# Attend stage of a graph layer: two chunks summed in one PSUM bank and fetched in one load, chunks paired across tiles done at the end

**Profile.** One profiled execution on the slowest core, in us unless ns is written; L12 is line 12 of the kernel. 1 busy time (PEld: TensorE's weight loads), 2 busy tenths in 40 slices (PEclk: granted clock), 3 DMA queues, 4 the chain that ended last, 5 costly groups with the idle time before them and its releaser, 6 DMA issues. The chain is left out here.

```text
span 2150.2 us, 37434 instructions
## 1 busy us (share of the span) xinstructions
PE 1453.8 (68%) x6640; PEld 829.1 (39%) x6652; DVE 1465.3 (68%) x4166; ACT 603.6 (28%) x1336; POOL 1070.4 (50%) x1066
## 2 busy tenths in 40 slices
PE   1772676666666738886106888814887878887896
PEld 0331343333333426664104555512343433443453
DVE  4886655454544429998898989996556555655387
ACT  1651444444444400000104665500000000000243
POOL 3002677777777730000004888824777777777000
PEclk9995788888888955555657999966878887877898
DMA  5522888888887549994004777724333333334201
GB/s 116 141 74 76 271 310 301 292 290 300 287 300 270 201 145 341 335 329 147 0 0 150 213 212 213 223 65 138 105 105 104 105 104 105 105 105 99 31 25 36
DMA packets 248937, 363.81 MB, mean 169 GB/s; under 512 B 62423, under 2 KB 192240, under 8 KB 248804
## 3 DMA queue, kind: packets, MB, share of 16 engines
q0 software_dynamic: 53248, 156.99, 21.6%
q1 hardware_dynamic: 145330, 128.38, 19.8%
q10 hardware_dynamic: 50226, 76.90, 12.0%
HBM read 243.85 MB, written 124.89 MB: 171 GB/s over the span
## 5 line engine op out<-in xcount | busy, mean ns | idle before, releaser
L1187 POOL DMA_INDIRECT rows<-exchange_row,exchange_idx x416 | 424.4, 1020 | 160.8 <-issue 115.6
L1873 POOL DMA_INDIRECT neighbours_nbr<-h_rows,src_of x416 | 394.8, 949 | 179.0 <-issue 68.8
L1683 POOL TENSOR_TENSOR attend_msg<-attend_val,scores_or_h 128x512 f32<-128x512 f32 x208 | 213.4, 1058 | 416.7 <-DMA attend_val<-rows 392.0
L1910 PE MATMUL neighbours_nb_ps<-neighbours_nbr,neighbours_oh 128*128 128x272 f32 x832 | 297.5, 475 | 92.1 <-DMA neighbours_nbr<-h_rows,src_of 34.0
L1172 PE MATMUL exchange_psV<-tab,exchange_hot 128*128 x1248 | 317.0, 377 | 0.0
L1096 ACT ACTIVATE exchange_row<-exchange_psV 128x512 f32<-128x512 f32 x416 | 222.7, 604 | 301.4 <-DMA rows<-exchange_row,exchange_idx 198.8
L1962 DVE TENSOR_TENSOR acc<-acc,neighbours_nb_ps 128x272 f32 x416 | 179.0, 430 | 176.3 <-PE neighbours_nb_ps L1910 175.9
L1729 PE MATMUL attend_att_ps<-attend_msg,attend_oh 128*128 128x272 f32 x832 | 219.9, 414 | 47.6 <-DVE acc L1762 28.6
L1910 PEld LDWEIGHTS neighbours_nb_ps<-neighbours_nbr,neighbours_oh 128*128 128x128 f32 x832 | 152.9, 211 | 219.2 <-DVE neighbours_nbr L1948 166.2
L1410 PE MATMUL scores_psQ<-tab,scores_hot 128*128 x1248 | 179.5, 283 | 64.5 <-DVE scores_hot L1420 35.9
L1169 PE MATMUL exchange_psV<-parts,exchange_A6T 111*128 111x256 bf16 x416 | 130.0, 313 | 107.9 <-ACT exchange_row L1096 106.5
(11 more groups left out here) (330 smaller groups left out, 1979.4 us busy)
## 6 DMA issues: line engine op xcount, KB each, us to landing
attend_val<-rows SPq DMA_DIRECT2D x416, 128.0 KB, 2.4
scores_kq<-rows ACTq DMA_DIRECT2D x208, 128.0 KB
scores_kq<-rows SPq DMA_DIRECT2D x208, 128.0 KB, 3.9
scores_hot<-slotT SPq DMA_DIRECT2D x26, 512.0 KB
scores_or_h<-loT ACTq DMA_DIRECT2D x22, 512.0 KB
scores_or_h<-keyT ACTq DMA_DIRECT2D x22, 512.0 KB, 5.1
exchange_hot<-loD ACTq DMA_DIRECT2D x22, 512.0 KB, 6.2
exchange_rec_in<-planes SPq DMA_DIRECT2D x416, 2.0 KB
```

The costliest lines, as they stand in the source:

```text
L1187: pool.indirect_dma_start(out=s.rows, out_offset=bass.IndirectOffsetOnAxis(ap=idx[:, j // G % 4, j % G:j % G + 1], axis=0), in_=row[:, j % ...
L1683: pool.tensor_tensor(msg[:, half, q:q + 2, 0:DIM].rearrange("p g (h d) -> p g h d", h=H), val[:, group, q:q + 2, :].rearrange("p g (h d) - ...
L1873: pool.indirect_dma_start(out=nbr[j % TWO][:, 0:DIM], out_offset=None, in_=s.h_dram, in_offset=bass.IndirectOffsetOnAxis(ap=s.src_of[:, j: ...
L1910: pe.matmul(ps[q % 4][:, 0:LW], oh[:, half, q, :], nbr[half * G + q][:, :], start=True, stop=True).then_inc(summed, 1)
```

**Old kernel.**

- median of 3 runs: 2149.96 us (2149.16 to 2152.19)
- the profiled execution: its own time, its span: 2152.02 us, 2150.2 us
- busy in the span: TensorE, VectorE, GpSimd, ScalarE: 1453.8, 1465.3, 1070.4, 603.6 us
- attend stage: first product starts, last addition ends: 1158.6 us, 1411.3 us
- VectorE busy in 1200 to 1300 us and 1300 to 1400 us: 90.39 us, 92.41 us
- GpSimd busy in the same: 84.76 us, 84.06 us
- TensorE busy in the same, granted clock: 87.24 us, 86.57 us, 1.00
- DMA engines' busy share in the same, rate: 0.73 and 0.71, 216 and 213 GB/s

**Reference program.**

```python
n, e = x.shape[0], edge_index.shape[1]
qkv = x @ Wqkv + bqkv                       # q, k: 16 heads of 8; v: 16 heads of 16
s, t = edge_index[0], edge_index[1]
ke = k[t] + (edge_attr @ Wk_rpe + bk_rpe).reshape(e, H, D)
qe = q[s] * SCALE + (edge_attr @ Wq_rpe + bq_rpe).reshape(e, H, D)
compat = jnp.einsum('ehd,ehd->eh', qe, ke)
attn = _segment_softmax(compat, s, n)       # over the edges of one source node
msg = (v[t] * attn[..., None]).reshape(e, DIM)
out = jax.ops.segment_sum(msg, s, num_segments=n)
```

**Change tried.** Two neighbouring chunks of one tile (an even one and the odd one behind it) are multiplied into the same PSUM bank, as one accumulation, and added to the tile's sum together; the banks go to pairs in turn, sixteen chunks deep. One load fetches 256 rows for both. Where the odd chunk belongs to another tile than the even one, its one-hot is emptied, and that chunk (one per tile at most, 24 places in all) goes through load, weighting, one-hot, product and addition alone after the loop, unrolled, with its number read from a list; unused places take an empty one-hot. The list is made from the chunk counts in the exchange stage. The array of rows in DRAM gets 128 more rows of padding.

```diff
@@ exchange, slots()
                     link(dve.tensor_tensor(ends, ends, s.tot_b[:, :], ALU.subtract))
+                    link(dve.tensor_copy(odd_i[:, 0, :], upto[0:1, :]))
+                    link(dve.tensor_scalar(odd_i[:, 1, :], odd_i[:, 0, :], 1, None, ALU.bitwise_and))
...
+                    link(dve.tensor_copy(s.lone[0][:, :], odd[:, 1, :]))
...
+                    link(dve.tensor_copy(s.lone[1][:, :], odd[:, 2, :]))
@@ attend, sync
-                        for q in range(G):
+                        for q in range(0, G, 2):
                             at = sp.snap(first[group * G + q], min_val=0, max_val=E)
-                            sp.dma_start(val[:, group, q, :], s.rows[bass.ds(at, P), 0:DIM]).then_inc(val_in[group], 16)
+                            sp.dma_start(val[:, group, q:q + 2, :], s.rows[bass.ds(at, 2 * P), 0:DIM]
+                                         .rearrange("(k p) f -> p k f", p=P)).then_inc(val_in[group], 16)
+                chunk = [sp.alloc_register(f"att_lone{q}") for q in range(G)]
+                for group in range(LONE // G):
+                    sp.load(chunk, s.lone[0][0:1, 1 + group * G:1 + (group + 1) * G])
+                    sp.wait_ge(weighted, J + group * G + G)
+                    for q in range(G):
+                        c = sp.snap(chunk[q], min_val=0, max_val=J - 1)
+                        sp.load(first[q:q + 1], s.start_of[0][0:1, bass.ds(c, 1)])
+                        at = sp.snap(first[q], min_val=0, max_val=E)
+                        sp.dma_start(val[:, group, q, :], s.rows[bass.ds(at, P), 0:DIM]).then_inc(val_in[group], 16)
@@ attend, gpsimd, after the loop
+                    pool.wait_ge(val_in[group], J * 2 + 16 * G)
+                    for q in range(G):
+                        c = pool.snap(chunk[q], min_val=0, max_val=J - 1)
+                        pool.wait_ge(summed, J + group * G + q + 1)
+                        pool.tensor_tensor(msg[:, group % 2, q, 0:DIM].rearrange("p (h d) -> p h d", h=H),
+                                           val[:, group, q, :].rearrange("p (h d) -> p h d", h=H),
...
@@ attend, tensor
                             if q % 2 == 0:
-                                pe.wait_ge(even_made, g_half + q // 2 + 1)
+                                pe.wait_ge(even_made, pair + q // 2 + 1)
+                                pe.wait_ge(added, pair + q // 2 + 1)
...
-                            pe.wait_ge(added, g + q + 1)
-                            pe.matmul(ps[q][:, 0:UW], oh[:, half, q, :], msg[:, half, q, :], start=True,
-                                      stop=True).then_inc(summed, 1)
+                            pe.matmul(ps[half * 4 + q // 2][:, 0:UW], oh[:, half, q, :], msg[:, half, q, :], start=(q % 2 == 0),
+                                      stop=(q % 2 == 1)).then_inc(summed, 1)
+                for k in range(LONE):
+                    pe.wait_ge(copied, J + k + 1)
+                    pe.wait_ge(lone_made, k + 1)
+                    pe.wait_ge(weighted, J + k + 1 + FOUR)
+                    pe.wait_ge(added, J // 2 + k + 1)
+                    pe.matmul(ps[k % G][:, 0:UW], oh[:, k // G % 2, k % G, :], msg[:, k // G % 2, k % G, :], start=True,
+                              stop=True).then_inc(summed, 1)
@@ attend, vector
-                dve.tensor_scalar(minus, s.relS[:, 0:J], -1.0, None, ALU.mult).then_inc(negated, 1)
+                dve.tensor_tensor(twin[:, :], tiles[:, :, 0], tiles[:, :, 1], ALU.is_equal).then_inc(zeroed, 1)
...
+                dve.tensor_scalar(by_two(minus)[:, :, 1], twin[:, :], -1.0, 1.0, ALU.mult, ALU.add).then_inc(negated, 1)
...
-                        for q in range(G):
-                            if q % 2 == 0:
-                                onehot(g + G, 1 - half, q)
+                        for q in range(0, G, 2):
+                            onehot(g + G, 1 - half, q)
...
-                            acc = s.acc[q % 2]
+                            acc = s.acc[q // 2 % 2]
                             dve.tensor_tensor(acc[:, bass.ds(t, 1), :], acc[:, bass.ds(t, 1), :],
-                                              ps[q][:, None, 0:UW], ALU.add).then_inc(added, 1)
+                                              ps[half * 4 + q // 2][:, None, 0:UW], ALU.add).then_inc(added, 1)
+                dve.wait_ge(even_made, J // 2 + G // 2)
+                for group in range(LONE // G + 1):
...
+                    for q in range(G):
+                        if group < LONE // G:
...
+                            dve.tensor_scalar(oh[:, group % 2, q, :], s.iota[:, :], s.relS[:, bass.ds(c, 1)], None,
+                                              ALU.is_equal).then_inc(lone_made, 1)
+                        if group:
...
+                            dve.tensor_tensor(acc[:, k + 1, :], acc[:, k + 1, :], ps[k % G][:, 0:UW], ALU.add).then_inc(added, 1)
```

More of the change, by code:

```diff
@@ L141, in _ @@
                 sp.dma_start(s.rows[E:EPAD, :], pad[:, :]).then_inc(pads, 16)
+                sp.dma_start(s.rows[EPAD:EPAD + P, :], pad[:, :]).then_inc(pads, 16)
                 sp.dma_start(s.planes[None, :, E:EPAD], pad_planes[:, :, :]).then_inc(pads, 16)
-                sp.wait_ge(pads, 32)
+                sp.wait_ge(pads, 48)
             @block.gpsimd
@@ L959, in stage_exchange @@
         few = lambda a, dt=F32: words[:, 3 * J + a * NT:3 * J + (a + 1) * NT].bitcast(dt)
+        own = words[0:1, 3 * J + 8 * NT + 2 * P:3 * J + 13 * NT + 2 * P].rearrange("p (a t) -> p a t", a=5)
+        odd, odd_i = own[:, 0:3, :], own[:, 3:5, :].bitcast(I32)
         slotT = words[0:QJ, 3 * J + 8 * NT:3 * J + 8 * NT + 2 * P].bitcast(BF16)
@@ L1284, in slots @@
                     link(dve.tensor_tensor(ends, ends, s.tot_b[:, :], ALU.subtract))
+                    link(dve.tensor_copy(odd_i[:, 0, :], upto[0:1, :]))
+                    link(dve.tensor_scalar(odd_i[:, 1, :], odd_i[:, 0, :], 1, None, ALU.bitwise_and))
+                    link(dve.tensor_copy(odd[:, 0, :], odd_i[:, 1, :]))
+                    link(dve.tensor_scalar(odd[:, 1, :], tiles[0:1, :], 1.0, None, ALU.min))
+                    link(dve.tensor_tensor(odd[:, 0, :], odd[:, 0, :], odd[:, 1, :], ALU.mult))
+                    link(dve.tensor_tensor(odd[:, 1, :], odd[:, 0, :], upto[0:1, :], ALU.mult))
+                    link(dve.tensor_copy(s.lone[0][:, :], odd[:, 1, :]))
+                    link(dve.tensor_scalar(odd[:, 2, :], odd[:, 0, :], -float(J), float(J), ALU.mult, ALU.add))
+                    link(dve.tensor_tensor(odd[:, 2, :], odd[:, 2, :], odd[:, 1, :], ALU.add))
+                    link(dve.tensor_copy(s.lone[1][:, :], odd[:, 2, :]))
                     link(dve.scalar_tensor_tensor(out=node, in0=upto, scalar=float(P), in1=ends, op0=ALU.mult, op1=ALU.subtract))
@@ L1647, in stage_attend @@
 def stage_attend(nc, s):
+    LONE = NT - 1
     with ExitStack() as ctx:
@@ L1655, in stage_attend @@
         off = sb("off", [P, 2, P], F32)
+        twin = sb("twin", [P, J // 2], F32)
+        lone_made = sem("lone_made")
         minus = s.validS
@@ L1679, in _ @@
                         g, half = i + group * G, group % 2
-                        pool.wait_ge(val_in[group], i * 4 + 16 * G)
+                        pool.wait_ge(val_in[group], i * 2 + 8 * G)
                         for q in range(0, G, 2):
@@ L1686, in _ @@
                                                ALU.mult).then_inc(weighted, 2)
+                chunk = [pool.alloc_register(f"att_lone{q}") for q in range(G)]
+                for group in range(LONE // G):
+                    pool.load(chunk, s.lone[0][0:1, 1 + group * G:1 + (group + 1) * G])
+                    pool.wait_ge(val_in[group], J * 2 + 16 * G)
[4 more added lines that the diff above has]
+                                           val[:, group, q, :].rearrange("p (h d) -> p h d", h=H),
+                                           s.score[:, bass.ds(c, 1), :].rearrange("p g h -> p (g h)")[:, :, None]
+                                           .to_broadcast([P, H, DIM // H]), ALU.mult).then_inc(weighted, 1)
             @block.scalar
@@ L1712, in _ @@
                                            scale=-1.0).then_inc(odd_made, 1)
+                chunk = [act.alloc_register(f"att_lone{q}") for q in range(G)]
+                for group in range(LONE // G):
+                    act.load(chunk, s.lone[0][0:1, 1 + group * G:1 + (group + 1) * G])
+                    act.wait_ge(summed, J + group * G + G)
+                    for q in range(G):
+                        c = act.snap(chunk[q], min_val=0, max_val=J - 1)
+                        act.activation(msg[:, group % 2, q, DIM:UW], s.score[:, bass.ds(c, 1), :].rearrange("p g h -> p (g h)"),
+                                       ACT.Copy).then_inc(copied, 1)
             @block.tensor
@@ L1719, in _ @@
                     for group in range(4):
-                        g, half, g_half = i + group * G, group % 2, n * TWO + group * (G // 2)
```

(58 more changed lines are left out.)

**Estimate beforehand.** The prediction took VectorE to bound the attend loop, with GpSimd and TensorE next. Loop -30, lone chunks +21 and small additions +1 summed to -8 us: 2142 us, range 2131 to 2160.

**Outcome.** Change in run time: -0.89%.

The changed kernel takes 2129.73 us (median of 6 runs, 2127.48 to 2134.84) against 2148.87 us for the kernel before in the same runs: 19.1 us less, ratio 0.9911 (95% interval 0.9898 to 0.9924).

A forecast was written before the change was run, and what follows sets the result against it.

The forecast's parts named there:

- VectorE sets the pace: Attend loop: VectorE's one-hots and additions, 260.7 us of partly overlapping work, were said to limit the 252.7 us stage.
- halved issues move the same bytes: Loads of the attend loop: half as many issues carry the same bytes, so no saving was counted for them.
- one addition less per pair: VectorE in the attend loop: one of two additions per pair goes, at 0.39 us per addition.
- A gap of 0.9 us per pass of VectorE, from its own register load and branch: Attend loop: VectorE's 23 idle gaps, 21.2 us in all, were read as its own pass heads, though the view named TensorE.
- GpSimd keeps its pass edges and some of the load waits: 222 us: Attend loop after the change: GpSimd's 214 us plus pass edges and some of 13.9 us load waits; 222 us, 30 less.
- The price of a new pair on VectorE, 0.65 us: Attend loop: a pair with one addition was to cost VectorE about 0.65 us, so VectorE no longer limits.
- 21 us for the lone chunks: After the loop: 24 lone chunks add 16 us of VectorE work and some 5 us more, 21 in all.
- the 5 us inside the term for register loads and the refill of the pipe: Lone chunks after the loop: register loads ahead of each transfer and refilling the pipe add some 5 us.
- The rival of the forecast: GpSimd and TensorE stall one another, loop only to 240 us, tail 30 us: about 2168 us; chance of slower 0.19.
- the 1 us for small additions elsewhere: Small additions for the pair flags and for the lists in the exchange stage were to cost about 1 us.

**Why the prediction was right in direction and wrong in size.**

**The main cause.** Before the change the attend stage went at the speed at which SyncE could issue its loads: 416 issues 0.52 us apart and 3.04 us from the last issue of a pass to the first of the next, 252.4 us in all, in a stage of 252.7 us, without one wait on SyncE. The change halves the issues; that opens the stage, and the loop falls by 39.6 us to 213.1 us, of which the lone chunks (odd chunks of another tile, done alone behind the loop) take 18.7 us back. With the loads alone put back to 128 rows, the changed kernel took 2172.76 us instead of 2129.73: its loop went back up to 245.8 us although its sums were paired, and the lone chunks, whose loads then come later, took 28.0 us. And 1.8 us more at each head of a pass on SyncE (its registers loaded twice) made the kernel before 20.3 us slower.

**"VectorE sets the pace" was the step that failed.** The prediction took it from VectorE's busy time, 260.7 us of overlapping work in 252.7 us, and from its gaps. VectorE was the second limit: when the kernel before got 256-row loads and kept all its additions (it then leaves out the own rows of some odd chunks, with the same amount of work), the loop fell from 252.7 to 238.6 us and the kernel to 2139.35 us, 10.8 us less. Only behind the loads do the paired sums count: with them, and without the lone chunks, the loop was 213.0 us and the kernel 2112.62 us, 26.7 us less again. Paired sums with 128-row loads left the loop at 245.8 us, so neither half gives the 213 us alone. The view of waits showed SyncE's part only in small: GpSimd waited 13.9 us for loads. I take most of the rest of its 38.6 us of waiting to be the same lag, seen through buffers up to 24 chunks deep as waits of other engines for one another; no run separates that.

**The halved issues were put at nothing, since "halved issues move the same bytes".** The bytes did not bind: with half the issues they went at 258 GB/s instead of 216. The issues did. So the direction came out right by luck: the saving that the forecast did count, one addition less per pair, gave with 128-row loads and the lone chunks a kernel 22.7 us slower than the one before.

**"A gap of 0.9 us per pass of VectorE, from its own register load and branch" held.** The view of waits put these gaps down to TensorE, but the register load stands in the records of VectorE's queue, in the kernel before and in the changed one:

```profile
L1751 DVEq TENSOR_LOAD <-tile_of x26: 1097/1100/1141, 1157.7 to 1402.6; - x26
```

```profile
L1812 DVEq TENSOR_LOAD <-tile_of x26: 1096/1101/1136, 1156.3 to 1363.1; - x26
```

It takes 1.10 us at the head of every pass. With 256-row loads alone the gaps came 25 times, 1.0 us each, once per pass, and GpSimd stood with them. In the changed kernel the load takes as long, but from 1200 to 1360 us VectorE works on beside it without a gap. With one addition fewer per pair its queue may get far enough ahead for that; this was not tried.

**"GpSimd keeps its pass edges and some of the load waits: 222 us" was the mis-sized term.** GpSimd kept next to nothing: 3.6 us idle, the loop at 213.1 us, about 208 times 1.02. The load waits that I carried over went with SyncE's lag, which the change removes. This is 9 of the 11 us between the forecast gain of 8 and the measured 19. The price of a new pair on VectorE, 0.65 us, does not follow from the numbers given for it (0.90 less 0.39 is 0.51); in the changed kernel's drain, with GpSimd done, pairs started 0.58 us apart.

**"21 us for the lone chunks" was near.** They took 18.7 us behind the loop. The runs agree within their spread: without them the kernel took 2112.62 us, 17.1 us less than with them. Of the 5 us inside the term for register loads and the refill of the pipe, the trace shows TensorE standing 3.0 us before the first lone product, while VectorE, behind the loop's last addition, loads its registers and makes the first one-hot. The rival of the forecast, GpSimd and TensorE stalling one another and a tail of 30 us, did not come. Of the 1 us for small additions elsewhere nothing can be read: the attend stage starts between 1153.8 and 1160.7 us in the six profiles.

The Trainium skill, "Perfetto Trace Analysis", section "What 'DMA-bound' means", lists the issuing engine's sequencer, solid with DMA slices, as a bound of its own beside the DMA engines. This trace agrees on the bound: SyncE issued through 252.4 us without a wait while the DMA engines were 0.73 and 0.71 busy, and the same bytes in half the issues went at 258 GB/s instead of 216. It does not agree on the sign: the slices were not solid, 0.33 us of each 0.52, and the missing waits gave SyncE away.

**What to carry to other kernels.**

When several engines are each some 84 to 92% busy and wait on one another in turn, look for the one that waits for nobody, and look at queues that issue transfers, which no busy table holds: issues times their distance, plus the heads of the passes, against the length of the stage. Put the limits in order before pricing a change (here 253, 239 and 213 us for SyncE, VectorE and GpSimd), since what a cut on one engine is worth ends at the next. A tail of special cases behind a loop, 18.7 us here, is paid in full, so it has to be set against the step between two limits.

**What the hardware showed beyond that.**

A load of 256 rows holds SyncE's queue hardly longer than one of 128: 373 ns against 333 in the view of the tiles, and issues about 0.57 against 0.52 us apart. Loading 32 registers from SBUF takes SyncE 1.87 us by its own records, and one register 0.27 us, so the time does not grow in step with the number of registers; loading the 32 a second time added 1.79 us to a head. The records are those of the kernel before and of the changed kernel's lone chunks:

```profile
L1666 SPq TENSOR_LOAD <-start_of x13: 1861/1867/1897, 1142.8 to 1378.3; - x13
```

```profile
L1697 SPq TENSOR_LOAD <-start_of x24: 268/274/283, 1352.1 to 1376.8; - x24
```

VectorE's one-hot (fp32 from SBUF to SBUF, with a scalar per partition) takes 0.28 us while GpSimd is idle. While GpSimd multiplies it took mostly 0.40 us in the kernel before and 0.75 us in the changed one, and the difference lies in when it starts. A stretch of the changed kernel's timeline:

```profile
1339.67 5.13 POOL L1710 TENSOR_TENSOR attend_msg<-attend_val,scores_or_h 128x512 f32<-128x512 f32 x5
...
1340.08 0.73 DVE L1805 TENSOR_SCALAR attend_oh<-iota,by_source 128x128 f32<-128x128 f32 x1
1340.74 0.42 DVE L1822 TENSOR_TENSOR acc<-acc,attend_att_ps 128x272 f32 x1
1341.09 0.75 DVE L1805 TENSOR_SCALAR attend_oh<-iota,by_source 128x128 f32<-128x128 f32 x1
1341.75 0.42 DVE L1822 TENSOR_TENSOR acc<-acc,attend_att_ps 128x272 f32 x1
1342.10 0.74 DVE L1805 TENSOR_SCALAR attend_oh<-iota,by_source 128x128 f32<-128x128 f32 x1
```

GpSimd's instructions start at 1339.67, 1340.68, 1341.70 and 1342.72; the one-hots end at 1340.81, 1341.84 and 1342.84, each 0.12 to 0.14 us behind a change of GpSimd's instruction. In the kernel before, GpSimd's instructions start at 1300.05 and 1301.06, and one-hots of 0.40 us end at 1300.17 and 1301.19, again 0.12 to 0.13 us behind. GpSimd itself keeps its 1.02 us. The additions, with one operand in PSUM, keep their 0.42 us. The Trainium skill, "SBUF — State Buffer", section "Who interferes with whom", says that such a VectorE instruction can need a port that it shares with GpSimd, and that whoever comes second is blocked for the whole instruction of the other; the trace agrees for VectorE, 0.75 against 0.28 us. That waiting is counted as VectorE's busy time, so VectorE shows 100% busy in a loop that it no longer limits.
